# Four-layer graph network on eight cores: layer 1 of two graphs without its transposed output, filler products in the last stretch, and rebuilt engine orders

## The edit

For the two single graphs the contents of layer 1 lose O. Their A now multiplies the transposed probabilities of each head by the values in one step, so that tokens by features appear in PSUM directly: eight products with a 128x128 stationary operand and 32 moving columns, in place of eight products with a 128x32 stationary operand and 128 moving columns, a VectorE copy and two transposes. Items 0 to 6 keep O and A as they were. Filler products are now also put into the planned gaps of TensorE whose following task is planned to end in the last 30 us; they fill 0.7 of a gap (0.9 before). The planned costs change with this, and LEAN and SLOT_LEAN have new values, so that the orders of all engines are rebuilt.

```diff
@@ -62,7 +62,7 @@
 
     first = [("X", 0), ("X", 1), ("Y", 0), ("X", 2), ("Y", 1), ("O", 0), ("X", 3), ("A", 0), ("Y", 2), ("Y", 3), ("O", 1), ("A", 1)]
     if n == 1:
-        first = [("X", 0), ("X", 1), ("Y", 0), ("Y", 1), ("O", 0), ("A", 0)]
+        first = [("X", 0), ("X", 1), ("Y", 0), ("Y", 1), ("A", 0)]
     start = [("T", 0)] + [("P", g) for g in range(n)] + [("R", 0)]
     return ([(1, *c) for c in start[n > 1:] + first] + [(2, *c) for c in start + [("X", 0), ("A", 0)]]
             + [(3, *c) for c in start + [("X", 0), ("Y", 0), ("A", 0)]])
@@ -109,7 +109,8 @@
 WAKE = {("act", "dve"): -38, ("act", "pe"): 28, ("act", "pool"): -20, ("dve", "act"): -62, ("dve", "pe"): 66, ("dve", "pool"): -35,
         ("pool", "act"): -115, ("pool", "dve"): -116, ("pool", "pe"): -60, ("sp", "pe"): 50}
 WINDOW = 50
-FILL = 0.9
+FILL = 0.7
+LAST_STRETCH = 30000
 CONSTS = 4300
 SMALL_PRODUCT = 56
 IDLE_PRODUCT = 213
@@ -118,17 +119,17 @@
 FLAT_ISSUE, FLAT_LANDS = 640, 1900
 
 LEAN = [
...
 ]
-SLOT_LEAN = [64791, -462009, -471897, ...]
+SLOT_LEAN = [-12631, 2124272, 90686, ...]
 SLOT_TASKS = ("agg", "gates_h", "gates_u", "gates_r", "gates_z", "gates_rz", "gates_hn", "pre", "gru", "split", "turn")
 LOADS = (["wT_0", "wih_0", "wih_1", "wih_2", "xT_0", "vectors", "whh_0", "whh_1", "whh_2", "x_0", "adj_0", "xT_1", "x_1", "adj_1", "wT_1", "wT_2", "bias1"]
          + [f"{m}_{p}" for p in (2, 3) for m in ("xT", "x", "adj")] + ["p1T", "p2T", "p3T"]
@@ -327,13 +328,13 @@
             if kind == "O":
                 deps += [att("act", (layer, "Y", 2 * u + 1))]
             if kind == "A" and layer == 1:
-                deps += [att("dve", (layer, "O", u))]
+                deps += [att("dve", (layer, "O", u)) if n > 1 else att("act", (layer, "Y", 1))]
             if kind == "A" and layer == 3:
                 deps += [att("act", (layer, "Y", 0))]
             if kind == "A" and layer == 2:
                 deps += [att("dve", (2, "X", 0), 2)]
             spent = {"T": cost(0, 218), "P": 748 if layer == 1 else 718, "R": cost(20, 56), "X": (460 if q in FLAT else 690) if layer == 1 else cost(20, 168),
-                     "Y": 436 if layer == 1 else cost(0, 109), "O": 750, "A": 218 if layer == 1 else cost(0, 432)}[kind]
+                     "Y": 436 if layer == 1 else cost(0, 109), "O": 750, "A": 218 if layer == 1 and n > 1 else 1000 if layer == 1 else cost(0, 432)}[kind]
             task("pe", part, spent, *deps)
             drain[b] = me("dve")
             if kind == "T":
@@ -408,7 +409,7 @@
         if not end:
 
             n = int((start - IDENT_READY) / (2 * IDLE_PRODUCT))
-        if n and not k:
+        if n and (not k or done["pe", part] > max(done.values()) - LAST_STRETCH):
             out.append(("fill", k, n))
         out.append(part)
         end, k = done["pe", part], k + (part[0] in ("agg", "turn"))
@@ -1095,6 +1096,13 @@
                         c, row = divmod(h * C, P)
                         last = pe.matmul(bank[row:row + C, c * P:(c + 1) * P], h1[s][:, u, h * C:(h + 1) * C], probT[s][:, h, :], start=True, stop=True)
                     return last
+                if layer == 1 and n == 1:
+
+                    for half in range(2):
+                        pe.wait_ge(*drained(q, at(q, 1, "Y", half)))
+                    for h in range(H):
+                        last = pe.matmul(bank[:, h * C:(h + 1) * C], probT[s][:, h, :], h1[s][:, 0, h * C:(h + 1) * C], start=True, stop=True)
+                    return last
                 if layer == 1:
 
                     pe.wait_ge(*drained(q, at(q, 1, "O", u)))
```

More of the change, by code:

```diff
@@ L120 @@
 LEAN = [
[9 rows of a table removed]
[9 rows of a table added]
 ]
-SLOT_LEAN = [64791, -462009, -471897, -542428, -544303, -689702, -6411510, -6427869, -4870427, -380868, -789137, -4804767, -6466245, -414611, -194437, -493858, -286153, -478681, -4918217, -4927865, -4837559, -5516678, -580816, -6135112]
+SLOT_LEAN = [-12631, 2124272, 90686, 2259740, -792, -421484, -434724, 1959033, 554348, 1961866, 443383, 420691, -54457, 630129, -259326, -570124, 356727, 558495, 84858, -466743, 2129285, -118069, 2139875, -1053650]
 SLOT_TASKS = ("agg", "gates_h", "gates_u", "gates_r", "gates_z", "gates_rz", "gates_hn", "pre", "gru", "split", "turn")
```

## The computation

```python
# layer 0, three steps
m = jnp.einsum('bnd,de->bne', h, weight[i]); aggr = jnp.einsum('bst,bsd->btd', A, m)
h = _gru_cell(aggr, h, w_ih, w_hh, b_ih, b_hh)
# layer 1, 8 heads of 32 features
h = (x @ proj_kernel + proj_bias).reshape(b, n, H, C_HEAD)
logit = jax.nn.leaky_relu(lf[:, :, None, :] + ls[:, None, :, :], negative_slope=ALPHA)
logit = jnp.where(G[..., None] == 1, logit, NEG_INF)
attn = jax.nn.softmax(logit, axis=2)
out = jnp.einsum('bijh,bjhc->bihc', attn, h)
# layers 2 and 3: one head; softmax over columns (with elu) and over rows
h_prime = jnp.einsum('bij,bjo->bio', att, h)
# after each layer
x = _layernorm(x + layer(x), axis=-1)
```

## Where the time went without the edit

| what | value |
|---|---|
| time, median of 3 runs | 404.69 us (404.39 to 404.98) |
| the profiled execution's own time | 404.23 us |
| its span on the slowest core | 402.4 us |
| spans of the 8 cores | 399.0 to 402.4 us |
| mean granted TensorE clock of the 8 cores | 0.983 to 0.994 |
| PE busy | 381.0 us (95%) |
| DVE busy | 267.5 us (66%) |
| ACT busy | 269.9 us (67%) |
| POOL busy | 193.6 us (48%) |
| share of PE in the chain that ended last | 84% |

### Profiler output for the unedited kernel

One profiled execution on the slowest core, in us unless ns is written; L12 is line 12 of the kernel. 1 busy time (PEld: TensorE's weight loads), 2 busy tenths in 40 slices (PEclk: granted clock), 3 DMA queues, 4 the chain that ended last, 5 costly groups with the idle time before them and its releaser, 6 DMA issues.

```text
span 402.4 us, 9109 instructions; the slowest of 8 cores (399.0 to 402.4 us)
## 1 busy us (share of the span) xinstructions
PE 381.0 (95%) x3222; PEld 356.3 (89%) x3224; DVE 267.5 (66%) x684; ACT 269.9 (67%) x760; POOL 193.6 (48%) x435
## 2 busy tenths in 40 slices
PE   7999999999999999999999999999999997888781
PEld 6999999999999999999999999999999985776660
DVE  3886624467557676777646668594746679998673
ACT  2353544445898766749758756657559989999853
POOL 3040224466405667675443546565653234746573
PEclk9999999999999999999999999999999999999886
DMA  7883000032000000303000000000000000000002
GB/s 200 241 252 107 0 2 2 0 94 77 19 2 2 2 2 0 93 29 93 2 29 2 0 2 2 2 0 29 28 29 2 2 2 1 2 2 1 2 27 79
DMA packets 14249, 14.70 MB, mean 37 GB/s; under 512 B 7253, under 2 KB 8829, under 8 KB 14205
## 3 DMA queue, kind: packets, MB, share of 16 engines
q1 hardware_dynamic: 14205, 14.13, 12.1%
HBM read 10.37 MB, written 2.10 MB: 31 GB/s over the span
## 4 chain that ended last, share of the span: by engine, by line
PE 84%; ACT 5%; DVE 5%; DMA 3%; issue 2%; POOL 0%; SPq 0%; POOLq 0%; DVEq 0%
PE gates_rz L865 11%; PE gates_rz L866 11%; PE gates_rz L867 11%; PE gates_ih L865 6%; PE gates_ih L867 5%; PE gates_ih L866 5%; PE node_bank L941 5%; PE att_bank L883 5%; PE att_bank L1088 3%; PE att_bank L1113 3%; PE node_bank L993 3%; PE att_bank L865 2%; PE att_bank L867 2%; PE att_bank L866 2%; PE att_bank L1096 2%
## 5 line engine op out<-in xcount | busy, mean ns | idle before, releaser
L780 POOL TENSOR_TENSOR hn<-h_feat,tr 128x256 f32<-128x256 f32 x48 | 36.5, 762 | 89.9 <-ACT tr L1164 89.9
L865 PE MATMUL gates_rz<-h_hi,whh_hi 128*128 128x256 f32 x192 | 58.4, 304 | 0.0
L865 PE MATMUL gates_rz<-u_hi,wc_hi 128*128 128x256 f32 x192 | 56.8, 296 | 0.2 <-DVE u_lo L1353 0.2
L866 PE MATMUL gates_rz<-h_lo,whh_hi 128*128 128x256 f32 x192 | 53.7, 280 | 0.0
L867 PE MATMUL gates_rz<-h_hi,whh_lo 128*128 128x256 f32 x192 | 53.6, 279 | 0.0
L866 PE MATMUL gates_rz<-u_lo,wc_hi 128*128 128x256 f32 x192 | 53.6, 279 | 0.0
L867 PE MATMUL gates_rz<-u_hi,wc_lo 128*128 128x256 f32 x192 | 53.6, 279 | 0.0
L1358 DVE SCALAR_TENSOR_TENSOR hn<-tr,hn 128x256 f32<-128x256 f32 x48 | 23.1, 482 | 41.9 <-ACT hn L1159 41.8
L1153 ACT ACTIVATE tr<-gates_rz,half_b 128x256 f32<-128x256 f32 x48 | 22.7, 473 | 38.1 <-PE gates_rz L867 37.5
L865 PEld LDWEIGHTS gates_rz<-u_hi,wc_hi 128*128 128x128 f32 x192 | 36.2, 188 | 1.5 <-issue 0.6
L1198 ACT ACTIVATE prob<-prob,mtop 128x128 f32<-128x128 f32 x96 | 37.2, 394 | 0.2 <-DVE mtop L1428 0.2
(11 more groups left out here) (245 smaller groups left out, 1264.0 us busy)
## 6 DMA issues: line engine op xcount, KB each, us to landing
h_feat<-in_xT SPq DMA_DIRECT2D x8, 256.0 KB, 4.7
x_in<-in_x SPq DMA_DIRECT2D x8, 256.0 KB, 5.9
again<-in_xT SPq DMA_DIRECT2D x7, 256.0 KB, 4.4
out<-result SPq DMA_DIRECT2D x7, 256.0 KB, 2.0
flat_rows<-sel SPq DMA_DIRECT2D x6, 256.0 KB, 5.9
adj_in<-in_adj SPq DMA_DIRECT2D x8, 128.0 KB, 6.1
y<-in_wT SPq DMA_DIRECT2D x2, 256.0 KB, 5.4
xn<-in_wih SPq DMA_DIRECT2D x2, 256.0 KB, 5.3
```

Source lines behind the costliest of these rows:

```text
L780: pool.tensor_tensor(dd[c][:], h_feat[r][:, c, :], nn[c][:], ALU.subtract).then_inc(d_ready[c], 1)
L865: pe.matmul(o, w_hi, x_hi, start=start, stop=False, skip_group_check=True)
L866: pe.matmul(o, w_hi, x_lo, start=False, stop=False, skip_group_check=True)
```

## A guess before measuring

TensorE was taken as almost never idle until about 340 us, then a tail chain of short steps through TensorE, ScalarE and VectorE. Sum: 404.7 - 1.5 - 0.8 - 0.7 = 401.7 us, range 398.2 to 405.0 us.

## Timing with the edit

About level: a run takes 0.39% more time than it did.

The changed kernel took 406.10 us (405.43 to 406.89, 6 runs), the kernel before 404.61 us (404.05 to 405.06, 6 runs). The ratio is 1.0039 with a 95% interval of 1.0024 to 1.0053, so the change made the kernel slower by 1.5 us.

A forecast was written before the change was run, and what follows sets the result against it.

The forecast's parts named there:

- Fillers: In the tail's last stretches, filler products keep TensorE's granted clock full more often; counted as 1.5 us gained.
- The warning that fillers delay real products: In the tail, where the run lacks a planned gap, fillers delay real products; counted as 1 us of loss.
- Token-major product: Layer 1 of the single graphs: path from O products to first transpose shortens by about 1 us; counted as 0.8 us.
- Rebuilt orders: A better packed tail gains about 1.7 us, against 1 us lost to fillers in the way; 0.7 us net.
- The way to the other side: Tail: fillers push real chain products back 3 us, clock falls anyway, about 406.0 us; slower by over 0.2%: 0.16.

## Review

### Why the prediction was wrong

It said 401.7 us, within 398.2 to 405.0, and 406.1 us were measured. The main cause of the measured outcome is the token-major product of layer 1 in the two single graphs: put alone into the kernel before, with all other instructions in the old order, it took the time from 404.8 to 408.6 us, and in the new orders, without late fillers, from 405.2 to 407.3 us. The rebuilt orders cost something too. In ratios to the kernel before, the new orders alone measured 1.0022, with the product added 1.0073, and with the late fillers as well, which is the changed kernel, 1.0039. That is + 0.9 us (orders), + 2.1 us (product) and - 1.4 us (fillers); these steps add up because each is the difference of two neighbours. Against the prediction the product is off by 2.9 us, the orders by 1.6 us and the fillers by 0.1 us; with their intervals that is the 4.4 us between 401.7 and 406.1.

- **Fillers, said to give back 1.5 us of clock.** The size held. Left out of the changed kernel, the time rose from 406.1 to 407.3 us; put alone into the kernel before, it fell from 404.8 to 403.2 us, and there the granted clock from 378 to 396 us went from 0.72, 0.89 and 0.78 to 1.00 on the same core, as the prediction had it. In the new orders the place was another one: without fillers the clock is 1.00 from 378 to 390 us anyway, and low only at the end, where the last four passes of 256 columns take 1.71 to 1.92 us on three cores; with fillers they take 0.93 us on all eight. The warning that fillers delay real products has no weight here: they stand in the chain of waits, where they look like a cost (10.6% of the last 60 us of the slowest core), and the kernel without them is slower.
- **Token-major product, said to give 0.8 us by a shorter path of a single graph: the step that failed most, in sign.** The time from the first product to the VectorE step that uses the result did fall for one of the two graphs, from 2.80 to 2.05 us. For the other it rose from 2.66 to 3.09 us, as VectorE does other steps first. And where the prediction said that a single graph ends last, in the changed kernel a pair has the last product of the chain on all eight cores. Two costs were missed beside that.
  - The length. Eight products were estimated at 1.0 to 1.3 us, from a row of the profile that has four products with 256 columns in 0.92 us. They took 1.94 us. The rows count passes, and an fp32 product here takes two, each with a load of its own: the 0.92 us were two products, and the eight are sixteen passes. For one pass the estimate was about right (1.0 to 1.3 us over eight is 0.13 to 0.16 us, and 0.12 us were measured); the count was half of what it is. Sixteen passes with 128x128 loads take 1.94 to 2.10 us with 32 columns and 2.02 us with 128 in the old order, so fewer columns save nothing there. The old O products load 128x32 and took 0.64 us for sixteen passes of 128 columns; that it is the load that sets the 0.12 us is inferred from this, as the two products differ in more than the load. So TensorE is taken for 0.9 us more for each single graph, at a place where the projection and the products of other graphs stand behind it in its order. With wide products, behind which the clock stays up, the kernel before with the product alone has a ratio of 1.0054, so the length costs about 2.2 us by itself there.
  - The clock. In the kernel before with the token-major product alone the granted clock fell to 0.58 from 362 to 366 us, right after the products; four passes behind them took 1.87 us in place of 0.87. With 128 columns in place of 32, and nothing else changed, the clock stayed at 1.00 there on all eight cores, and the kernel took 406.5 us in place of 408.6. From the products of the first single to those of the second it is 7.6 us before, 8.5 us with wide products and 10.0 us with narrow ones: 0.9 us are the length, 1.5 us the clock. In the changed kernel the clock fell behind the products on six of eight cores, and those have a last stretch about 1 us longer than the two others. In its time the clock's share is not resolved: with wide products it took 405.4 us, a ratio of 1.0032 (1.0014 to 1.0051) against 1.0039 (1.0024 to 1.0053). The prediction priced the clock only where it was low before, and did not ask whether the new instructions could bring it down where it was full.
- **Rebuilt orders, said to gain 0.7 us net of 1 us of harm by fillers: failed in sign as well.** With the new orders alone, the old O products put back by hand, the kernel took 405.2 us, a ratio of 1.0022 (1.0004 to 1.0040), about 0.9 us of loss. The stretch behind layer 0 is 63.4 us long in the mean of the cores against 62.1 us. What in the orders costs it was not isolated. One difference stands in the traces: from the last product of the chain to the end of the span 5.5 to 5.6 us pass in the kernel before, where that product is a single graph's, and 6.8 to 7.0 us in the changed kernel, where it is a pair's. The plan that chose the orders books 1000 ns for the new products, where 1.94 us were measured, and fixed durations that know no clock.
- **The way to the other side was named wrongly.** It put 406.0 us down to fillers in the way and a clock that falls in spite of them at the end. The time came out close to that for another reason.

On TensorE: Matmul & The Clock Gate, section "LDWEIGHTS (loading the stationary operand)", the Trainium skill states that the load's time goes with the columns of the stationary operand and not with its rows. The trace agrees on the columns: the record of a 128x32 load lasts 106 to 110 ns, that of a 128x128 load 186 to 192 ns. Both have 128 rows, so no run here shows the other half. In its section "What's actually happening" the same page of the Trainium skill says the gate has two rates and follows how busy TensorE has been. The trace agrees with two rates: four passes of 256 columns take 0.87 us with the granted clock at 1.00 and 1.87 us behind the fall. But busy time as the trace records it does not tell the two cases here apart: on core 1 of the kernel before with the product alone TensorE is recorded busy for 3.33 of the 4 us from 358 to 362 us with narrow products and for 3.45 us with wide ones, and the clock from 362 to 366 us is 0.58 in the first and 1.00 in the second.

### What to carry to other kernels

Count an fp32 product by its passes and their weight loads, not by its columns: to save a transpose by turning the stationary operand from 32 to 128 columns can cost more TensorE time than the transpose did (1.94 us in place of 1.02 here). Before a row of the profile is used as a price, check whether its count is of products or of passes. Where the chain is a relay between engines, look at the granted clock behind every new group of narrow products; if it falls, what stands on TensorE behind it is paid at half rate, also in graphs that were not touched. Fillers in a tail can be worth their place in the chain: judge them by leaving them out, with all other instructions in the same order, and not by their share of the chain.

### What the runs showed of the hardware

In one execution of the kernel before with the token-major product alone, sixteen fp32 passes with 128x128 stationary operands and 32 moving columns (1.94 to 2.10 us) were followed by a granted clock of 0.57 to 0.65 from 362 to 366 us on the cores 0, 1, 3, 4 and 5, of 0.75 and 0.81 on two, and of 1.00 on one. The same passes with 128 columns (2.02 us) were followed by 1.00 on all eight. This was not expected: passes that kept TensorE taken for 2 us without a break were followed by a lower clock on seven cores of eight, and with nothing changed but their width on none. What in the narrow passes lowers it was not tested. The length of the sixteen passes is nearly the same for both widths, so the wider product was free in TensorE time, and the kernel with it was 1.9 us faster.
